# Perceiver cross-attention kernel: context rows loaded at other places of the DMA queue, their statistics taken in other steps, a root one step sooner, and TensorE's wait for the spread keys behind the values

**Trace summary.** One profiled execution on the slowest core, in us unless ns is written; L12 is line 12 of the kernel. 1 busy time (PEld: TensorE's weight loads), 2 busy tenths in 40 slices (PEclk: granted clock), 3 DMA queues, 4 the chain that ended last, 5 costly groups with the idle time before them and its releaser, 6 DMA issues.

```text
span 810.8 us, 22755 instructions
## 1 busy us (share of the span) xinstructions
PE 751.5 (93%) x7122; PEld 418.6 (52%) x7122; DVE 559.9 (69%) x1399; ACT 609.7 (75%) x1086; POOL 545.3 (67%) x745
## 2 busy tenths in 40 slices
PE   5598999999999999999999999999999999899766
PEld 3344544556464555545554655555555546455423
DVE  5776776666666767666666667676766666586677
ACT  5479788887868687888878696868788887865262
POOL 4366676686867768686868677686868686766122
PEclk9799999999999999999999999999999999999797
DMA  5303322121222202121212212121212121110001
GB/s 178 79 6 93 78 75 73 43 61 56 57 60 56 58 17 63 45 71 42 63 52 58 58 55 62 32 58 32 71 45 72 40 60 56 47 43 19 4 1 53
DMA packets 95820, 44.42 MB, mean 55 GB/s; under 512 B 66500, under 2 KB 87848, under 8 KB 95656
## 3 DMA queue, kind: packets, MB, share of 16 engines
q1 hardware_dynamic: 95728, 43.93, 19.5%
q10 hardware_dynamic: 56, 0.05, 0.0%
HBM read 24.20 MB, written 3.34 MB: 34 GB/s over the span
## 4 chain that ended last, share of the span: by engine, by line
PE 65%; DVE 14%; issue 10%; ACT 5%; POOL 3%; DMA 1%; DVEq 1%; ACTq 0%; SPq 0%; POOLq 0%
PE bank L1496 14%; PE bank L1576 7%; PE bank L1459 6%; PE bank L1463 5%; PE bank L1461 5%; PE bank L1414 4%; PE bank L1593 3%; DVE mx L1940 3%; PE bank L1431 3%; PE bank L1611 2%; PE bank L1390 2%; DVE qkl_l L1936 2%; PE bank L1430 2%; PE bank L1648 1%; ACT qkl_h L1118 1%
## 5 line engine op out<-in xcount | busy, mean ns | idle before, releaser
L867 POOL TENSOR_TENSOR p<-arena,p 128x512 f16<-128x512 f32 x256 | 297.9, 1169 | 133.0 <-ACT arena L1137 131.9
L1146 ACT ACTIVATE p<-bank,maskbias 128x512 f16<-128x512 f32 x224 | 155.2, 693 | 103.5 <-PE bank L1463 101.5
L1496 PE MATMUL bank<-p,xv 128*128 128x512 f16 (+1 forms) x768 | 182.3, 380 | 5.3 <-POOL arena L915 3.7
L1940 DVE TENSOR_REDUCE mx<-bank 128x1 f32<-128x464 f32 x256 | 154.0, 632 | 17.8 <-PE bank L1431 16.1
L1137 ACT ACTIVATE arena<-bank,maskbias 128x512 f32<-128x512 f32 x224 | 155.0, 692 | 0.0
L1496 PEld LDWEIGHTS bank<-p,xv 128*128 128x128 f16 (+1 forms) x768 | 58.2, 97 | 74.5 <-issue 25.6
L1936 DVE TENSOR_TENSOR qkl_l<-bank,qkl_h 128x512 f16<-128x512 f32 x64 | 41.1, 686 | 68.9 <-ACT qkl_h L1118 68.8
L1459 PE MATMUL bank<-qkc_h,xtT_h 128*128 128x512 f16 (+1 forms) x256 | 86.5, 389 | 0.0
L1463 PE MATMUL bank<-qkc_h,xtT_l 128*128 128x512 f16 (+1 forms) x256 | 85.0, 379 | 0.0
L1461 PE MATMUL bank<-qkc_l,xtT_h 128*128 128x512 f16 (+1 forms) x256 | 85.0, 379 | 0.0
L1431 PE MATMUL bank<-xtT_h,qkc_h 128*128 128x400 f16 x256 | 83.4, 338 | 0.0
(11 more groups left out here) (283 smaller groups left out, 1576.0 us busy)
## 6 DMA issues: line engine op xcount, KB each, us to landing
arena<-den_dram SPq DMA_DIRECT2D x62, 128.0 KB, 3.2
qkc_h<-arena SPq DMA_DIRECT2D x30, 256.0 KB, 2.4
qkc_l<-arena SPq DMA_DIRECT2D x30, 256.0 KB, 2.5
raw<-in_ctx SPq DMA_DIRECT2D x32, 192.0 KB, 2.4
lt<-lt_dram SPq DMA_DIRECT2D x60, 32.0 KB, 2.1
arena<-in_L_xattn_Wkv SPq DMA_DIRECT2D x1, 1024.0 KB, 7.8
raw<-in_ctx SPq DMA_DIRECT2D x64, 8.0 KB, 2.0
ltT_dram<-x_all SPq DMA_DIRECT2D x4, 256.0 KB, 2.8
```

The source lines that it names most:

```text
L867: g.tensor_tensor(p_halves[0:r, slot, 1, :], p_all[0:r, (plan.halves_made(0, k, t) - 1) % 2, :], p_halves[0:r, slot, 0, :], ALU.subtract). ...
L1146: a.activation(p_halves[0:r, slot, 0, :], sbank[t % SRING][0:r, :], ACT.Exp, bias=bias)
L1496: op = mm(bk[:, :], halves_of[at, row, :], p_halves[at, slot, prob, :], start=tile < 2 and n == 0, stop=last and n == 2)
L1940: v.tensor_reduce(mx[:, hq_tile, part:part + 1], bk[:, 0:width], AX.X, ALU.max).then_inc(s_jobs_taken, 1)
```

**Old kernel.**

- median of 3 runs: 812.42 us (810.31 to 812.51)
- profiled execution, its own time: 812.56 us
- its span in the trace: 810.8 us
- mean granted TensorE clock: 0.978 of full speed
- busy: PE (TensorE matmul): 751.5 us, 93%
- busy: DVE (VectorE): 559.9 us, 69%
- busy: ACT (ScalarE): 609.7 us, 75%
- busy: POOL (GpSimd): 545.3 us, 67%
- chain that ended last: PE 65%, DVE 14%, issue 10%, ACT 5%, POOL 3%, DMA 1%

**Computes.**

```python
x = x + xattn(ctx_1024, layernorm(x), mask, ...)   # 16 heads of 64; keys and values: normalised context rows and latents
x = x + attn(layernorm(x), ...)                    # 16 heads of 8, 64 rows attend to one another, linear bias
x = x + ffn(layernorm(x), ...)                     # 128 -> 352 -> 128, activations and weights rounded to 8 bits

def xattn(x, latents, mask, ...):
    xn, ln = layernorm(x) * g_x + b_x, layernorm(latents) * g_l + b_l
    q, (k, v) = ln @ Wq, split(concat(xn, ln) @ Wkv)
    sim = where(mask_full, q * scale @ k.T, -max)
    return layernorm(softmax(sim) @ v @ Wout) * g_o + b_o
```

**Change tried.** In plan WINDOW the statistics of an even batch's context rows move from step 4 of the pair to step 1, those of an odd batch from step 12 to step 8 (its reciprocal root from step 13 to step 10); the first two batches keep their places. The two places in the SyncE queue where context rows are loaded become: the even batch's rows at the head of a pair, the odd batch's behind the latents of the first half. The second root of the output norm (P1) moves from step 11 to 10. In TensorE's program the waits that come before the self-attention scores (`before_self_scores`, in step 1 of the next pair) move from before the values of the step to behind them. In `move_queries` the expression is written in another form with the same value.

```diff
--- before.py
+++ after.py
@@ -169,7 +169,7 @@
 
 
 WHOLE = Plan(0, ({0}, {0}), dict(
-    STATS={14: (0, 5), 15: (5, 9), 16: (9, 13)}, AGGR=17, RSTD=18, XHAT=20, MASK=21,
+    STATS=[{14: (0, 5), 15: (5, 9), 16: (9, 13)}] * 3, AGGR=[17] * 3, RSTD=[18] * 3, XHAT=20, XHAT_ODD=20, MASK=21,
     START=dict(QP=[-3, -3], QC=[-2, -2], QL=[-1, -1], T=[0.5, 1.5, 2.5, 3.5], MAX=[11 + m // 3 + 0.5 * (m % 3 > 0) for m in range(32)], MT=23),
     ODD=dict(T=[0.5, 1.5, 2.5, 3.5], MAX=[11 + m // 3 + 0.5 * (m % 3 > 0) for m in range(32)], MT=23),
     NEXT=dict(QP=[5.5, 6.5], QC=[24.5, 26.5], QL=[33.5, 35.5]),
@@ -179,12 +179,12 @@
     VBLK=29, KEXP=30, SC=34, ALIBI=[35, 37], SMAX=37, SHIFT=38, EXP=40, PT=[41, 43], PT_OUT=[42, 44],
     PV=45, CX=47, CXT=48, CXT_OUT=49, WO=50, X2=51, P2=51))
 WINDOW = Plan(N - 400, ({0, 1, 2, 3, 4}, {0, 1, 2, 3, 4}), dict(
-    STATS={4: (0, 4)}, AGGR=4, RSTD=5, XHAT=6, MASK=5,
+    STATS=[{1: (0, 4)}, {0: (0, 4)}, {4: (0, 4)}], AGGR=[1, 0, 4], RSTD=[5, 2, 5], XHAT=6, MASK=5, XHAT_ODD=6,
     START=dict(QP=[-3, -3], QC=[-2, -2], QL=[-1, -1], T=[-2.5], MAX=[1, 1, 2, 2, 3, 3, 4, 4], MT=4.25),
     ODD=dict(T=[0], MAX=[2.5, 3, 3, 3.5, 4, 4, 4.5, 5], MT=6), AHEAD=[15.5],
     NEXT=dict(QP=[0, 0.5], QC=[1.5, 6.5], QL=[8.5, 9.5]),
     EVEN=dict(T=[7.5], MAX=[10.5, 11, 11, 11.5, 12, 12, 12.5, 13], MT=14.25), XV={2: (0, 4)},
-    RDEN=(3, 7), MOVE=11, ST1=[4, 4, 6, 6], YN=[7, 7], XB=8, ST2=8, M0=9, P0=9, X1=10, X1B=20, M1=10, P1=11,
+    RDEN=(3, 7), MOVE=11, ST1=[4, 4, 6, 6], YN=[7, 7], XB=8, ST2=8, M0=9, P0=9, X1=10, X1B=20, M1=10, P1=10,
     XH=12, XHT=13, XHT_OUT=13, QKV=14, QKV_OUT=14, VBLK=15, KEXP=15.5, SC=17, ALIBI=[18, 20], SMAX=21, SHIFT=23, EXP=24,
     PT=[24, 25], PT_OUT=[24, 25], PV=26, CX=27, CXT=28, CXT_OUT=28, WO=29, X2=30, P2=31.5))
 
@@ -637,7 +637,7 @@
             def move_queries(plan, pair, k):
 
                 sp.wait_ge(s_jobs_taken, plan.queries_through(pair, "QC", 1))
-                sp.wait_ge(s_scores_ready, (pair * 2 + k - 1) * plan.STEPS)
+                sp.wait_ge(s_scores_ready, (pair * 2 + k) * plan.STEPS - plan.STEPS)
                 sp.dma_start(qkc_h[:, k, :], qkn_h[:, k, :]).then_inc(s_qk_moved[k], 16)
                 sp.dma_start(qkc_l[:, k, :], qkn_l[:, k, :]).then_inc(s_qk_moved[k], 16)
 
@@ -745,14 +745,17 @@
                         b, par = i * 2 + k, k
                         pair = i if k == 1 else i - 1
                         more = not (last and k == 1)
+                        if k == 0 and not last:
+                            sp.wait_ge(s_xv_ready, b + 1)
+                            load_ctx(plan, b + 2, 0)
                         if since and k == 0:
                             move_queries(plan, i, 1)
                             rden_spread(b - 2, par)
                         if k == 1 and not last:
                             move_queries(plan, i + 1, 0)
-                        if not last:
+                        if not last and plan is WHOLE and k == 1:
                             sp.wait_ge(s_xv_ready, b + 1)
-                            load_ctx(plan, b + 2, par)
+                            load_ctx(plan, b + 2, 1)
                         if k == 1 and not last:
                             load_queries(plan, i + 2)
                         if since or k == 1:
@@ -763,6 +766,9 @@
 
                             sp.wait_ge(s_values_done, b * plan.STEPS + plan.LAT)
                             load_latents(b + 2, par)
+                        if k == 0 and not last and plan is WINDOW:
+                            sp.wait_ge(s_xv_ready, b + 2)
+                            load_ctx(plan, b + 3, 1)
                         if k == 1 and since < 2:
                             for j in ((1,), (3,))[since] if plan is WINDOW else ((1, 2, 3), ())[since]:
                                 store_block(j)
@@ -869,7 +875,7 @@
             def ahead(plan, n, par, t):
 
                 at, CH = plan.at, plan.CH
-                if t == at["RSTD"]:
+                if t == at["RSTD"][2 if isinstance(n, int) and n < 2 else par]:
                     pool.wait_ge(s_ctx_moments, n + 1)
                     g.tensor_tensor(ve[:, 0:CH], mv[:, 0:CH, 1], epsrow[:, 0:CH], ALU.add).then_inc(s_ctx_ve, 1)
                     if par == 1:
@@ -1119,7 +1125,7 @@
 
             def rows_normalised(plan, n, t):
 
-                if t == plan.at["XHAT"]:
+                if t == plan.at["XHAT" if isinstance(n, int) and n < 2 else "XHAT_ODD"]:
                     act.wait_ge(s_ctx_offset, (n + 1) // 2)
                     for c in range(plan.CH):
                         op = a.activation(raw[:, 1, c, 0:127], raw[:, 1, c, 0:127], ACT.Identity, scale=rstd[:, c:c + 1], bias=offset[:, c:c + 1])
@@ -1666,12 +1672,15 @@
                         b = i * 2 + k
                         scores(plan, i, k, t)
                         prep(plan, i, last, s)
-                        background(plan, i, since, s, before_self_scores)
+                        if plan is WHOLE:
+                            background(plan, i, since, s, before_self_scores)
                         if t >= LAG:
                             values(plan, i, k, t - LAG)
                         elif since or k == 1:
                             values(plan, i - 1 + k, 1 - k, t - LAG + plan.STEPS)
                         prep(plan, i, last, s + 0.25)
+                        if plan is WINDOW:
+                            background(plan, i, since, s, before_self_scores)
                         prep(plan, i, last, s + 0.5)
                         background(plan, i, since, s, tail)
                         if since < 2:
@@ -1883,14 +1892,15 @@
             def ahead(plan, n, par, t):
 
                 at, CH = plan.at, plan.CH
-                if t in at["STATS"]:
-                    if t == min(at["STATS"]):
+                which = 2 if isinstance(n, int) and n < 2 else par
+                if t in at["STATS"][which]:
+                    if t == min(at["STATS"][which]):
                         dve.wait_ge(s_ctx_loaded[par], ctx_count(plan, n, par))
                         if happened(n):
                             dve.wait_ge(s_ctx_rstd, n)
-                    for c in range(*at["STATS"][t]):
+                    for c in range(*at["STATS"][which][t]):
                         v.bn_stats(st[:, c, :], raw[:, par, c, :])
-                if t == at["AGGR"]:
+                if t == at["AGGR"][which]:
                     dve.drain()
                     for c in range(CH):
                         op = v.bn_aggr(mv[:, c, :], st[:, c, :])
```

**After the run.** The edit hardly moved the run time (-0.37%).

The changed kernel takes 808.46 us (median of 11 runs, 807.12 to 809.87) against 811.14 us (810.08 to 813.05) for the kernel before: ratio 0.9963, 95% interval 0.9953 to 0.9973, faster by about 3 us. The profiled execution has a span of 806.4 us (before 810.8). Of those 4.4 us about 1.1 are a single long pair in the profiled execution of before, so that the ratio is the better figure.

A forecast was written before the change was run, and what follows sets the result against it. TensorE was taken to set the pace over most of a pair of about 44 us, VectorE's maxima and small norms over some 8 us. 812.4 less 1.2 for the spread keys gave 811.2 us, range 806.5 to 815.5 us.

The forecast's parts named there:

- The wait for the spread keys: TensorE ahead of the value matmuls: about 0.25 us for each of some 15 pairs goes, a third kept, about 1.2 us.
- Taking 1.2 us of statistics off VectorE's place behind the sixth maximum: VectorE: statistics with aggregation, about 1.2 us, move into its idle time in steps 8 and 1; their removal frees about nothing.
- The moved loads keep their slack: Context-row loads move into gaps of the queue; the copies behind them keep about a microsecond of slack.
- GpSimd's first subtraction: GpSimd's low half, behind the odd batch's root and sooner P1, ends near 427.5 instead of 426.12; values want it at 427.69.
- The strongest way to the other side: Low half 0.3 us late in every pair, VectorE's chain stretched too: 816.5 us; chance of slower 0.22.
- Sum: Whole kernel: 812.4 less 1.2 gives 811.2 us, no measurable change; chance of within 0.3% 0.45.
- a gain above 0.3%: Whole kernel: would need the keys' whole 0.25 us and some feedback on the maxima; chance 0.33.

**Why the forecast had the right range and the wrong reason.**

The main cause of the gain is a VectorE instruction that nobody edited. The norm `xh` of the previous pair's output, a float32 tensor_scalar from SBUF to SBUF, took 0.76 us in each steady pair before and 0.34 us after, because GpSimd's order changed beside it. Before, it started 0.48 us into a GpSimd subtraction of 1.16 us and ended 0.08 us behind its end. After, GpSimd has the odd batch's reciprocal root and the second root of the output norm ahead of its subtractions, and a boundary between two of them falls where `xh` runs: the first ends 0.18 us behind the start of `xh`, which costs nothing. `xh` stands in VectorE's chain of maxima, a stretch in which TensorE waits for VectorE, so that 0.38 us of a pair's 44.3 came off. Another 0.12 us came from TensorE's wait for the spread keys.

Three runs show that it is this overlap. With one wait added to the kernel before, so that GpSimd starts its subtraction behind `xh`, `xh` took 0.34 us, the pair 43.91 us instead of 44.30, and the kernel 807.65 us against 811.05. With only the second root of the output norm a step sooner in the kernel before, `xh` took 0.56 us, the pair 44.09 us, and the kernel 808.90 us against 811.05. With the second root of the output norm put back a step in the changed kernel, the subtraction started 0.07 us ahead of `xh`, which then took 1.17 us, and the kernel took 819.55 us, slower than before.

The Trainium skill, page "SBUF — State Buffer", section "SBUF: two separate sides", says that a VectorE instruction in a mode that uses two ports and a GpSimd instruction need the same pair of SBUF ports, that whichever starts first holds them as an exclusive lock for the whole instruction, and that the other blocks. That `xh` runs in such a mode no trace shows directly. With the rule the traces agree in every held case: `xh` ends 0.08 us behind the GpSimd instruction that it ran into, whether it was held for 0.2, 0.4 or 0.8 us.

Point by point:

- *The wait for the spread keys gives a third of its 0.25 us a pair, 1.2 us in all, since VectorE and ScalarE hold what follows.* Right in mechanism; the total fits, its parts do not. The wait was 0.21 us in a steady pair before, and 1.42 of its 3.7 us stood in one place near the end. With this part alone the pair was 0.13 us shorter and the kernel took 809.75 us against 811.01; in the changed kernel the query job behind the values waits 0.58 us for VectorE by its weight load, 0.42 us before.
- *Taking 1.2 us of statistics off VectorE's place behind the sixth maximum frees nothing.* Right. With loads and statistics moved alone, the ratio was 1.0009 (1.0000 to 1.0018) and the pair 44.28 us.
- *The moved loads keep their slack.* Right as far as the same run shows: moving them lost nothing.
- *GpSimd's first subtraction, behind both roots, would end near 427.5 us on the trace of before, just ahead of the values at 427.69, so the new order costs and brings nothing.* Here the forecast failed. The time of the subtraction was right: it ends at 424.12 us in the new trace, which is 427.5 on the old one, and the values didn't wait in any steady pair. But the step asked only who waits for GpSimd's result, not what runs beside it. That left out 0.38 us a pair, some 5 us over 13 pairs, about four times the whole gain of 1.2 us that was forecast.
- *The strongest way to the other side: the low half of the probabilities 0.3 us late in every pair, 816.5 us.* It was late in no steady pair, but in the last pass TensorE waits 2.35 us for it. There the sooner root makes GpSimd wait 3.73 us for VectorE's moments. With that root a step later in the last pass alone the kernel took 805.33 us, ratio 0.9929 against 0.9963: 2.8 us of the gain are given back there. No step of the forecast looked at the last pass. The wait itself cost TensorE 0.7 us, as the same wait did in the kernel before with only that root moved; about 1.7 us came from the granted clock, which was 0.50 for 3.4 us right behind the wait in the changed kernel and stayed at 1.00 in that one. What made it fall isn't shown.
- *Sum.* Forecast 811.2 us, 1.2 less than before, and no measurable change as the likeliest verdict; measured 808.46 us, ratio 0.9963, faster by more than 0.3%. What the sum lacked is about 5 us of gain and nearly 3 us of loss. The range of 806.5 to 815.5 us held the time partly by luck, because these two cancel in part; the 816.5 us of its own strongest counter-case lay outside it. For a gain above 0.3% the forecast asked for the keys' whole 0.25 us and some feedback on the maxima. The keys gave 0.12 us of a pair, and the maxima came sooner by `xh`, which the forecast priced nowhere.

The trace of before had the sign. In the list of `xh`'s instances, minimum, median and maximum were 347, 760 and 1169 ns for one shape:

```profile
L1969 DVE TENSOR_SCALAR xh<-x,smv,srs x16: 347/760/1169, 114.8 to 756.2; 128x128 f32<-128x128 f32 x16
```

Where the longest instance of one shape takes three times the shortest, it is worth asking whether it waits inside its own busy time, as it did here. The short one ran with GpSimd idle. After the change the same line reads:

```profile
L1979 DVE TENSOR_SCALAR xh<-x,smv,srs x16: 336/338/1170, 114.5 to 751.9; 128x128 f32<-128x128 f32 x16
```

**What to carry to other kernels.**

When work moves on GpSimd, look at what VectorE runs at the new and the old time as well as at who waits for the result: a short float32 tensor_scalar on the critical stretch cost 0.34, 0.56, 0.76 or 1.17 us here, by where it fell in a GpSimd instruction. Where such an instruction is critical and the GpSimd work has slack, one wait that lets it go first can pay, as it did with 3.4 us here. And a step number that is right for the loop is to be looked at again for the last pass, where other work shares the engine: here that was worth 2.8 us. When one and the same wait has different prices in two kernels, compare the granted clock behind it before looking for another dependence.

**What the runs showed of the hardware.**

- The busy time that the profile gives a VectorE instruction contains its wait for GpSimd. In the loop of the kernel before no idle time stands in front of `xh`, and the engine's busy share doesn't tell.
- The wait is until the end of the GpSimd instruction, not a slowing: 0.08 us from its end to the end of `xh` in five kernels in which it was held, for 0.2, 0.4 or 0.8 us. A GpSimd subtraction that ended 0.18 us behind the start of `xh` did not make it longer.
- `xh` is not alone. Of the four float32 tensor_scalar that normalise one batch's context rows in the kernel before, three take 0.33 us and the last 1.17, in each of the 13 steady pairs; it ends 0.08 us behind the subtraction. VectorE's maxima, read from the banks, take 0.59 to 0.64 us in every kernel here, with a subtraction beside them or without. Whether the held normalisation costs the kernel time wasn't tried.

```profile
453.12 1.94 DVE L1905 TENSOR_SCALAR raw<-raw,mv,rstd 128x127 f32<-128x127 f32 x4
453.63 1.34 POOL L867 TENSOR_TENSOR p<-arena,p 128x512 f16<-128x512 f32 x1 [0.33 <-ACT arena L1137]
```

- That subtraction, which starts while VectorE's instruction runs, takes 1.34 us instead of 1.16: GpSimd's time gets longer too.
- TensorE's granted clock can be at half speed for 3.4 us in the middle of busy work, in one kernel and not in another with the same 2.35 us wait and the same busy time before it (1.46 and 1.45 us of 3.80). It cost about 1.7 us.
